# Splitting the index copies of a graph kernel's edge stage and placing them between its gathers

## What was changed

The copy of four index columns becomes four copies of one column. The copy of column u for step k + 1 now stands right behind gather u of step k. Each gather waits for its own copy's count; it was one wait for all four. The wait for the slot's earlier gathers is made at the first of the four copies alone. Bytes gathered and all other engines' programs are unchanged.

```diff
-        def take_index(k):
-            if k.after(4):
+        def take_index(k, u):
+            if k.after(4) and u == 0:
                 alone(pool, gathered[k.slot], 16 * U * k.lap)
-            pool.tensor_copy(ixbuf[:, k.slot, :].bitcast(I32), col_step[:, bass.ds(k.n, 1), :].rearrange("p a u -> p (a u)")).then_inc(idx_ready, 1)
+            pool.tensor_copy(ixbuf[:, k.slot, u:u + 1].bitcast(I32), col_step[:, bass.ds(k.n, 1), u:u + 1].rearrange("p a u -> p (a u)")).then_inc(idx_ready, 1)
 
         def gather(k):
-            if (k + 1).inside(STEPS):
-                take_index(k + 1)
             if k.after(4):
                 pool.wait_ge(gw_done, k.n - 3)
-            alone(pool, idx_ready, k.n + 1)
             for u in range(U):
+                alone(pool, idx_ready, k.n * U + u + 1)
                 pool.indirect_dma_start(G[:, k.slot, u, :], None, table,
                                         bass.IndirectOffsetOnAxis(ap=ixbuf[:, k.slot, u:u + 1].bitcast(I32), axis=0)
                                         ).then_inc(gathered[k.slot], 16)
-
-        take_index(At(0, 0, 4))
+                if (k + 1).inside(STEPS):
+                    take_index(k + 1, u)
+
+        for u in range(U):
+            take_index(At(0, 0, 4), u)
```

## What the kernel has to compute

```python
# x: (6250, 256) f32; src, dst: (200000,) int32; 4 heads of 64 channels
Wh = (h @ W).reshape(N, HEADS, OUT_CH)
Wh_i = Wh[edge_row]
Wh_j = Wh[edge_col]
e = einsum('ehd,hd->eh', Wh_i, a_src) + einsum('ehd,hd->eh', Wh_j, a_dst)
e = leaky_relu(e, negative_slope=0.2)
e = exp(e - max(e, axis=0, keepdims=True))
e_sum = segment_sum(e, edge_row, num_segments=N)
alpha = e / (e_sum[edge_row] + 1e-15)
h_new = segment_sum(Wh_j * alpha[..., None], edge_row, num_segments=N)
```

## Baseline

| what | before |
|---|---|
| time, median of 3 (lowest to highest) | 4798.69 us (4742.02 to 4833.0) |
| the profiled execution's own time | 4794.28 us |
| its span | 4792.5 us |
| TensorE, weight load, VectorE (DVE) busy | 73%, 49%, 56% |
| ScalarE (ACT), GpSimd (POOL) busy | 35%, 55% |
| gathers of the edge stage | x1760, from 631.5 to 3711.9 us |
| index copies of the edge stage | x440 |

### One profiled run, no edit

The page is one execution under the profiler, slowest core; times in us unless marked ns, Lnnn a source line. Parts: engine busy times, 40 slices in busy tenths (PEclk is TensorE's granted clock), DMA queues, the critical chain, the costliest instruction groups (busy, mean ns, idle before and its releaser), DMA issues.

```text
span 4792.5 us, 83944 instructions
## 1 busy us (share of the span) xinstructions
PE 3489.3 (73%) x23357; PEld 2359.3 (49%) x23357; DVE 2684.2 (56%) x5938; ACT 1668.4 (35%) x4734; POOL 2637.0 (55%) x2667
## 2 busy tenths in 40 slices
PE   5888557777777778788888888888866337477674
PEld 2333233444444444566666666666644226366564
DVE  8888965666566566655555555555544535233112
ACT  3666422222223222344444444444432013133221
POOL 4566466777778787656565666655666020320232
PEclk8667678888789888889898899888976658698898
DMA  2222133433433433423232233222323124355475
GB/s 63 79 74 79 63 85 90 132 107 100 138 90 101 140 100 95 136 77 83 78 82 79 77 83 81 78 76 77 82 77 81 62 97 147 128 189 164 151 226 162
DMA packets 300551, 492.40 MB, mean 103 GB/s; under 512 B 76192, under 2 KB 215262, under 8 KB 300184
## 3 DMA queue, kind: packets, MB, share of 16 engines
q0 software_dynamic: 94960, 262.48, 19.6%
q1 hardware_dynamic: 198460, 222.19, 14.9%
q10 hardware_dynamic: 7020, 6.40, 0.4%
HBM read 393.60 MB, written 97.27 MB: 102 GB/s over the span
## 4 chain that ended last, share of the span: by engine, by line
PE 24%; another core or an unknown queue 11%; issue 9%; ACT 6%; DVE 4%; DMA 3%; ACTq 2%; SPq 1%; POOL 1%; DVEq 0%; POOLq 0%
PE bank L1799 4%; DMA room<-xs_dram 3%; PE bank L1844 3%; PE bank L1833 3%; PE bank L1982 3%; PE bank L1994 2%; ACT room L1019 2%; ACT away L971 2%; PE bank L1775 2%; ACTq L968 1%; PE bank L1841 1%; PE bank L1788 1%; ACT room L1000 1%; PE bank L1940 1%
## 5 line engine op out<-in xcount | busy, mean ns | idle before, releaser
L767 POOL DMA_INDIRECT room<-table,room x1760 | 1945.4, 1105 | 983.1 <-DVE room L1373 479.2
L1799 PE MATMUL bank<-room 128*128 128x260 f32 x3520 | 1022.9, 436 | 271.6 <-DVE room L1373 132.8
L1799 PEld LDWEIGHTS bank<-room 128*128 128x128 f32 x3520 | 727.6, 217 | 473.5 <-issue 365.0
L1373 DVE TENSOR_TENSOR room<-room 128x1024 f32<-128x1024 f32 x440 | 537.8, 1222 | 636.5 <-ACT room L980 490.7
L971 ACT ACTIVATE away<-bank,minus_p 128x512 bf16<-128x512 f32 x440 | 301.6, 685 | 1323.1 <-remote 848.1
L1393 DVE TENSOR_TENSOR room<-room 128x1024 f32<-128x1024 f32 x392 | 477.2, 1217 | 0.1
L1364 DVE TENSOR_TENSOR room<-bank,room 128x16 f32<-128x16 f32 x440 | 74.9, 170 | 586.9 <-remote 330.7
L1721 PE MATMUL bank<-room 128*128 128x264 f32 (+1 forms) x588 | 307.1, 663 | 68.3 <-issue 36.8
L1651 DVE TENSOR_TENSOR room<-bank,room 128x256 f32<-128x256 f32 x119 | 50.5, 424 | 546.5 <-PE bank L1994 425.9
L1808 PE MATMUL bank<-room 128*33 128x512 f32 (+1 forms) x1568 | 308.1, 448 | 39.0 <-issue 37.3
L974 ACT ACTIVATE OHT<-away,ones 128x512 bf16<-128x512 bf16 x440 | 317.5, 722 | 53.9
(11 more groups left out here) (282 smaller groups left out, 5005.9 us busy)
## 6 DMA issues: line engine op xcount, KB each, us to landing
room<-in_W1x SPq DMA_DIRECT2D x119, 514.0 KB
room<-table,room POOLq DMA_INDIRECT x1760
kv_dram<-room SPq DMA_DIRECT2D x49, 324.0 KB, 2.2
room<-kv_dram SPq DMA_DIRECT2D x196, 81.0 KB
room<-xs_dram SPq DMA_DIRECT2D x119, 128.0 KB
y_dram<-room SPq DMA_DIRECT2D x119, 128.0 KB
xs_dram<-room SPq DMA_DIRECT2D x10, 1408.0 KB
q_dram<-room SPq DMA_DIRECT2D x49, 192.0 KB, 1.8
```

The costliest lines, as they stand in the source:

```text
L767: pool.indirect_dma_start(G[:, k.slot, u, :], None, table, bass.IndirectOffsetOnAxis(ap=ixbuf[:, k.slot, u:u + 1].bitcast(I32), axis=0)).t ...
L1373: dve.tensor_tensor(Gw[:, h, :, 0:C].rearrange("p u (h d) -> p u h d", h=GH), G[:, s, :, 0:C].rearrange("p u (h d) -> p u h d", h=GH), ove ...
L1799: ins = pe.matmul(pbank[1 + h][:, 0:TW], OH[:, s, u, :], Gw[:, h, u, :], start=(u == 0), stop=(u == U - 1))
```

## Timing with the edit

The edit saved 2.3% of the run time.

The changed kernel takes 4677.26 us (median of ten runs, 4664.27 to 4682.58), against 4799.57 us for the kernel before (ten runs, 4742.02 to 4833.0): a ratio of 0.9768, 95% interval 0.9735 to 0.98. It is faster by 2.3% (the interval ends at 2%), and its runs scatter over 18 us instead of 91.

What follows compares the result with a forecast made beforehand. It took GpSimd's queue, nearly full in the key-value part (5.95 us of a 6.5 us step), as the bound there: 4798.7 us plus 47 us of copies less some 10 us of waits gave about 4835 us, range 4755 to 4930.

Steps and rivals of the forecast that it cites:

- Something else sets the pace in the query part, so its slack absorbs the loss.: Query part: GpSimd waits 338.1 us for DVE in 196 steps, 1.7 us a step; this slack absorbs the loss.
- An added copy costs 0.05 to 0.18 us, and 0.2 us a step will show in the key-value part, 47 us less 10 us for vanished waits.: Key-value part, GpSimd nearly full: three added copies a step cost 0.2 us, over some 235 steps 47 us, less 10 us.
- No gather waits for a fresh copy any more, some 10 us.: GpSimd's gathers: waits for the fresh index copy, 8.1 us in the key-value part and 29.3 us later, vanish.
- The way to the other side that was named: GpSimd: short copies fit the 0.30 us gaps; 64.6 us of copies and 37 us of waits halve; about 4750 us.

## Review

### Why the prediction was wrong

It said 4835 us, 4755 to 4930, and a kernel a little slower or the same. The kernel takes 4677 us.

**The main cause.** The added copies make GpSimd slow enough to be the last engine in most steps of the query part, the stretch of the edge stage in which the loop also carries the queries. GpSimd then hardly ever runs ahead until all four buffers for gathered rows are full and it has to stop, TensorE runs at nearly the full clock (0.99 granted from 2100 to 3300 us, 0.89 before), and the query part takes 1318 us instead of 1502. That GpSimd's pace does this, and not the index copies, is shown by two kernels that only give GpSimd copies that nobody reads. Three of them between the gathers gave 4675.06 us, the time of the change itself. Five of them ahead of the gathers, added to a kernel with the four split copies there (4847.35 us, query part 1498 us), brought it down to 4753.56 us (0.9938 of the kernel before, from 1.0087) and the query part to 1351 us. How GpSimd's stop and go slows TensorE is shown only in part, as said below.

**"Something else sets the pace in the query part, so its slack absorbs the loss."** This step failed. That GpSimd waited 1.7 us a step for DVE was read right from the rows, but taken for idle time of an engine that doesn't matter. It was the mark of an uneven rhythm: GpSimd ran ahead with its gathers and then stood, for up to 7.9 us; in the query part it stood 74 times for more than 1.5 us, after the change once. In that rhythm TensorE slowed down. In places it crawled, at one instruction in about 0.72 us inside a sum with nothing left to wait for; the semaphore counts of its matmuls, for which ScalarE waits, came up to 6 us late; and it had the half clock for 328 us of the query part, after the change for 20. Per step GpSimd's own work, without its waits for DVE, was 5.93 us before ((672.2 + 60.4 + 467.3 - 278.3) / 155.5 steps, 2100 to 3300 us), while the whole step took 7.7 us:

```profile
L767 POOL DMA_INDIRECT room<-table,room x622 | 672.2, 1081 | 467.3 <-DVE room L1373 278.3 <-issue 162.3 <-POOL room L758 26.6
L758 POOL COPY room<-col_step 128x4 int32 x156 | 60.4, 387 | 0.9
```

In the kernels in which it was 5.7 to 6.3 us the crawl stayed, with the half clock for 300 to 381 us of the query part. At 6.82 us (the change, and the three unread copies) and 6.93 us (the five) the crawl was gone from the query part, the half clock was down to 20, 34 and 72 us, and the step took just that work.

**"An added copy costs 0.05 to 0.18 us, and 0.2 us a step will show in the key-value part, 47 us less 10 us for vanished waits."** The mechanism was right, the size small: that part, the stretch in which the loop also makes the key-value features, went from 1363 to 1436 us, 73 us over 213 steps (not 235) or 0.34 us a step. In a quiet place the pitch of two gathers rose by only 0.05 to 0.08 us (1.33 against 1.28 or 1.25). But beside DVE's long operations a copy took 0.91 us (at 1214.48 us; 1.29 us at most) and the gather behind it 1.78 us. The Trainium skill, "GPSIMD Engine Reference", section "1. Specifications", says that GpSimd shares its way to SBUF with VectorE, with contention for DVE instructions that have two SBUF inputs; the weighting by DVE has two, and the trace agrees: the copy and the gather take 0.20 us and 0.98 us in the quiet place.

**"No gather waits for a fresh copy any more, some 10 us."** Worth nothing. With the copy of four columns moved behind the first gather, not split, that wait went from 26.6 us to 0.3 us (2200 to 3350 us), and the kernel took 4845.7 us, 0.86% more than the kernel before.

**The way to the other side that was named** was a saving on GpSimd, short copies that vanish in the gaps between gathers, at 4750 us. The gain came, but from the opposite: GpSimd's busy time rose from 2637.0 to 3209.1 us.

**What was ruled out.** That copies between the gathers are needed: with the five unread copies at the head the gathers follow one another 1.25 to 1.28 us apart, and the crawl is gone all the same. The bytes: with rows of 64 floats in place of 260, 28 GB/s instead of 80, the crawl stayed and the kernel took 4824.73 us, ratio 0.9986. The lead: with GpSimd two steps ahead at most instead of four it took 4849.08 us, ratio 1.0116. The loading of instructions: in every kernel the query part has five DMA packets of it, all in its first 60 us.

**What stays open.** Why TensorE suffers when GpSimd gathers fast and stops was not found. What tells the kernels apart is when TensorE's counts come: in the query part the counts of the feature transposes on TensorE came 0.91 to 1.58 us (median) behind the recorded end of their matmuls in the six kernels that crawl there, and 0.01 us in the three that don't. What holds the counts back is not shown. Nor is it shown that the rate of the gathers does it: over the whole stage eight of them in a row took less than 11.5 us, from the start of the first to the start of the ninth, in 5 to 21% of the places in the kernels that crawl and in 1% or less in the others, but in the query part alone in 0 to 3% everywhere, and with short rows nowhere, though it crawls there. How the 184 us divide was not separated. At the half clock the sixteen matmuls of L1844 took 1.92 us instead of 1.07, so the 308 us of half clock that went may be worth up to 308 x (1 - 1.07 / 1.92), some 140 us; this is an estimate from these numbers, for the case that TensorE sets the pace all that time. And one unread copy in the middle of the gathers gained 1.1% (4757.09 us, ratio 0.9889) with GpSimd's own work at 5.87 us a step and the crawl still there; the pace of GpSimd does not explain that.

### What to carry to other kernels

An engine that waits is not always one with harmless slack: where it sprints and is then stopped, look at what the other engines do meanwhile, above all at TensorE's clock, at matmuls with "issue" gaps inside one sum, and at engines that wait for matmuls recorded long before. A little more work on such an engine can be worth more than a little less, but test it with useless work first, as that tells at once whether the pace or the change is the cause. Count the stretches apart: here one part lost 73 us and the next won 184, and the total alone shows neither.

### What was not expected of the hardware

TensorE's instructions went one in about 0.72 us at a granted clock of 1.00, inside a sum that had nothing left to wait for. The semaphore counts of its matmuls came up to 6 us behind the matmuls' records (recorded at 2571.01 us, counted at 2577.01, followed by ScalarE at 2577.04), several of them at once. A row of four small copies on GpSimd took 0.54 us, and 0.69 with the 0.15 us to the next gather, about half of four times the 0.35 us (1224.12 to 1224.47) that each takes when a gather stands behind it.
